# A cross-interaction tower on one core: a fifth split unit per layer, and another order of look-ups, rest product and evacuations

## The diff under test

One more plain unit of layers 1 and 2 becomes a "D" unit, so that a layer has three plain, three "S" and two "D" units; in the last chunk's layer 2 the "D" units are "S" units, as before. The split ring has six places in place of five. The rest product of chunk c + 1 is made after the first unit of layer 1, and its load no longer waits for layer 0's products. The look-ups of a chunk are issued in batches of two, three and three: after layer 2's remainders, after layer 1's remainders, and after the rest's remainder. ScalarE evacuates layer 0's h tile later, after the fourth of five high parts of layer 2, and the kept half after the fifth; the dense parts are made at other places.

```diff
-KINDS = "PPSSPSDP"
+KINDS = "PPSDSSDP"
 SPLIT_UNITS = [k for k in range(UNITS) if KINDS[k] != "P"]
 PLAIN_UNITS = [k for k in range(UNITS) if KINDS[k] == "P"]
 SPLITS = len(SPLIT_UNITS)
...
 PLAIN_RING = 4
 WHOLE_RING = 3
 PSUM_RING = 1
-SPLIT_RING = 5
+SPLIT_RING = 6
 LAG = 2
 LOW_LAG = 3
 XREP_PARTS = 2
...
                 sp.wait_ge(x0_stored[c % 2], 32 * (c // 2 + 1))
                 if c:
                     sp.wait_ge(rest_made, c)
-                    sp.wait_ge(plain_made, plain_no[0, c - 1, UNITS0 - 1] + 1)
                 at = x0_dram[c]
                 n = cols[c]
...
                                    ap=[[n * step, count] for step, count in dims] + [[1, n]])
                 sp.dma_start(rest_rot[:, :, 0:n], window(0, (1, FIELDS), (FIELDS // 2, 2))).then_inc(rest_loaded, 16)
+                if c:
+                    sp.wait_ge(plain_made, plain_no[0, c - 1, UNITS0 - 1] + 1)
                 sp.dma_start(rows_of(rot[:], 0, 1, n), window(0, (1, FIELDS), (0, QUARTER))).then_inc(rot_loaded[0], 16)
                 for k in range(UNITS0):
                     sp.dma_start(rows_of(rot[:], 1 + UNIT * k, UNIT, n),
...
                     in_offset=bass.IndirectOffsetOnAxis(ap=idx[:, first_lookup[c] + q:first_lookup[c] + q + 1], axis=0),
                 ).then_inc(rows_gathered[u], 16)
+            def gather_part(c, part):
+                first = (0, lookups[c] // 4, lookups[c] * 5 // 8, lookups[c])
+                for q in range(first[part], first[part + 1]):
+                    gather(c, q)
             def make_rest_low(c):
                 pool.wait_ge(rest_high, 3 * c + 1)
                 n = cols[c]
...
                 for q in range(lookups[c]):
                     gather(c, q)
             make_rest_low(0)
-            for q in range(lookups[2] // 2):
-                gather(2, q)
+            gather_part(2, 0)
             for c in range(chunks):
                 make_lows(1, c)
+                if c + 2 < chunks:
+                    gather_part(c + 2, 1)
                 if c + 1 < chunks:
                     make_rest_low(c + 1)
                 else:
                     make_top1_low()
                 if c + 2 < chunks:
-                    for q in range(lookups[c + 2] // 2, lookups[c + 2]):
-                        gather(c + 2, q)
+                    gather_part(c + 2, 2)
                 make_lows(2, c)
                 if c + 3 < chunks:
-                    for q in range(lookups[c + 3] // 2):
-                        gather(c + 3, q)
+                    gather_part(c + 3, 0)
         @block.vector
         def _(dve):
...
                     if layer == 1 and k < UNITS // TURNS and k % per == 0:
                         dve.wait_ge(xrep_loaded[c % 2][k // per], 16 * QUARTER * (c // 2 + 1))
                     make_unit(layer, c, k)
+                    if layer == 1 and k == 0 and 0 < c < chunks - 1:
+                        make_rest(c + 1)
                     if k >= LAG and kind_of(layer, c, k - LAG, chunks) == "D":
                         make_low(layer, c, k - LAG)
                 for k in range(UNITS - LAG, UNITS):
...
             make_layer0(0)
             for c in range(chunks):
                 make_layer(1, c)
+                if c == 0:
+                    make_rest(1)
                 if c + 1 < chunks:
-                    make_rest(c + 1)
                     make_layer0(c + 1)
                 if c:
                     sum_kept01(c - 1)
                     sum_kept2(c - 1)
-                if c == 3:
-                    make_dense_low()
                 if c + 1 == chunks:
                     make_sums_low(first_sample[c])
                 make_layer(2, c)
+                if c == 3:
+                    make_dense_low()
             sum_kept01(chunks - 1)
             sum_kept2(chunks - 1)
             dve.wait_ge(score_acc, 1)
...
                     round_high(rest_parts[FIELDS * part:FIELDS * (part + 1), 0:cols[c]],
                                rest_whole[:, 0:cols[c]]).then_inc(rest_high, 1)
-            def evacuate(layer, c):
+            def evacuate_h(layer, c):
                 n = cols[c]
                 acc = y_of(layer, c)
                 if layer == 0:
...
                 bias = bias_sb[up, layer:layer + 1]
                 for at in (0, HALF):
                     relu(h[layer][0][at:at + HALF, 0:n], acc[up, 0:n], bias).then_inc(h_ready[layer][0], 1)
+            def evacuate_kept(layer, c):
+                n = cols[c]
+                acc = y_of(layer, c)
+                up = slice(HALF, P)
+                bias = bias_sb[up, layer:layer + 1]
                 if layer == 0:
                     if c >= 2:
...
                                w_whole[layer][:, j, :, :]).then_inc(w_high_ready, 1)
             act.wait_ge(bias_loaded, 16)
             make_rest_high(0, (0, 1, 2))
-            evacuate(0, 0)
+            evacuate_h(0, 0)
+            evacuate_kept(0, 0)
             for c in range(chunks):
                 turn_h(0, c)
                 for j, k in enumerate(SPLIT_UNITS):
...
                         evacuate2(c - 1)
                     if j == 2 and c + 1 == chunks:
                         make_top1_high()
+                if c == 2:
+                    make_dense_high()
                 if c + 1 < chunks:
                     make_rest_high(c + 1, (0, 1, 2))
                 else:
                     make_sums_high(c)
-                evacuate(1, c)
-                if c == 2:
-                    make_dense_high()
+                evacuate_h(1, c)
+                evacuate_kept(1, c)
                 turn_h(1, c)
                 for j, k in enumerate(SPLIT_UNITS):
                     make_high(2, c, k)
-                    if j == 1 and c + 1 < chunks:
-                        evacuate(0, c + 1)
+                    if j == SPLITS - 2 and c + 1 < chunks:
+                        evacuate_h(0, c + 1)
+                if c + 1 < chunks:
+                    evacuate_kept(0, c + 1)
             evacuate2(chunks - 1)
             act.wait_ge(top_loaded, 16 * 5)
             for t in range(tiles1):
```

## What the kernel has to compute

```python
e = stack([tbl_f[ids[:, f]] for f in range(32)], axis=1)       # 512 x 32 x 16
h = e; xs = []
for W, b in ((W0, b0), (W1, b1), (W2, b2)):
    z = (e[:, :, None, :] * h[:, None, :, :]).reshape(B, F * G, E)
    y = relu(einsum('oc,bce->boe', W, z) + b[None, :, None])   # 128 channels
    keep, h = (y[:, :64], y[:, 64:]) if not last else (y, y)
    xs.append(keep)
z = concatenate(xs, axis=1).sum(axis=2)                         # 512 x 256
h = relu(concatenate([z, dense_ctx], axis=1) @ W_top1 + b_top1)
y = relu(h @ W_top2 + b_top2) @ W_top3
```

## Where the time went without the edit

| what | value |
|---|---|
| three executions | 510.0, 511.4, 512.08 us |
| the profiled execution, its time and its span | 511.02 us, 509.2 us |
| TensorE (PE) busy | 476.2 us, 94% of the span |
| VectorE (DVE) busy | 442.5 us, 87% |
| GpSimd (POOL) busy | 397.4 us, 78% |
| ScalarE (ACT) busy | 329.5 us, 65% |
| TensorE waits that the trace names, 60 to 470 us | 0.5 us in all |
| VectorE remainder from PSUM (L435), x31 | 38.0 us, mean 1225 ns |
| GpSimd remainders of the last chunk's layer 2, x4, from 483.09 us | 9.41 us |

### Profiler output for the unedited kernel

One profiled execution on the slowest core, in us unless ns is written; L12 is line 12 of the kernel. 1 busy time (PEld: TensorE's weight loads), 2 busy tenths in 40 slices (PEclk: granted clock), 3 DMA queues, 4 the chain that ended last, 5 costly groups with the idle time before them and its releaser, 6 DMA issues.

```text
span 509.2 us, 4725 instructions
## 1 busy us (share of the span) xinstructions
PE 476.2 (94%) x1488; PEld 278.6 (55%) x1488; DVE 442.5 (87%) x384; ACT 329.5 (65%) x454; POOL 397.4 (78%) x248
## 2 busy tenths in 40 slices
PE   0079999999999999999999999999999999999997
PEld 0025665645556565656556565656566665656763
DVE  2259999998999999999999999999999999988730
ACT  2246859497585859587585859486675859587622
POOL 6738888879888888979888888979798888647360
PEclk9999999999999999999999999999999999999999
DMA  6679572909256371918265481907364462902000
GB/s 219 160 156 259 146 170 65 225 13 232 51 147 143 104 189 39 242 21 230 54 167 125 114 179 54 232 18 212 72 194 96 137 154 66 224 0 84 0 0 1
DMA packets 24379, 63.56 MB, mean 125 GB/s; under 512 B 6497, under 2 KB 11841, under 8 KB 20258
## 3 DMA queue, kind: packets, MB, share of 16 engines
q1 hardware_dynamic: 20258, 62.20, 47.4%
q0 software_dynamic: 4096, 1.06, 2.1%
HBM read 61.66 MB, written 1.57 MB: 124 GB/s over the span
## 4 chain that ended last, share of the span: by engine, by line
PE 85%; DVE 5%; ACT 3%; issue 3%; DMA 2%; POOL 1%; SPq 0%; DVEq 0%; ACTq 0%
PE y L570 39%; PE y L560 11%; PE y L547 11%; PE y L549 11%; PE y L532 10%; DVE z_plain L408 2%; POOL gathered L324 1%; DMA rot<-x_rows 1%; DVE z_whole L408 1%; DVE z_plain L399 1%; PE h1a L640 1%; ACT h0a L652 1%; PE h1b L640 1%; PE y L538 1%; ACT z_high L655 1%
## 5 line engine op out<-in xcount | busy, mean ns | idle before, releaser
L342 POOL TENSOR_TENSOR z_low<-z_whole,z_high 128x1024 fp32r<-128x1024 f32 x97 | 229.3, 2396 | 38.4 <-ACT z_high L655 38.2
L570 PE MATMUL y<-z_plain,w_plain 128*128 128x512 f32 x512 | 235.4, 592 | 3.0 <-DVE z_plain L408 3.0
L324 POOL DMA_INDIRECT gathered<-table,idx x128 | 123.3, 964 | 34.7 <-issue 32.8
L570 PEld LDWEIGHTS y<-z_plain,w_plain 128*128 128x128 f32 x512 | 96.6, 189 | 91.6 <-issue 84.0
L655 ACT ACTIVATE z_high<-z_whole 128x1024 fp32r<-128x1024 f32 x97 | 100.9, 1054 | 48.8 <-DVE z_whole L408 47.2
L547 PE MATMUL y<-z_high,w_high 128*128 128x512 f32 x256 | 123.5, 482 | 0.6 <-ACT z_high L655 0.3
L549 PE MATMUL y<-z_high,w_low 128*128 128x512 f32 x256 | 100.4, 392 | 0.0
L560 PE MATMUL y<-z_low,w_high 128*128 128x512 f32 x256 | 87.6, 444 | 0.0
L532 PE MATMUL y<-z_plain,w_sb 128*128 128x512 f32 x128 | 59.0, 604 | 26.3 <-DVE z_plain L399 26.3
L655 ACT ACTIVATE rest_parts<-rest_whole 32x512 fp32r<-32x512 f32 x48 | 30.2, 629 | 72.9 <-DVE rest_whole L389 72.1
L547 PEld LDWEIGHTS y<-z_high,w_high 128*128 128x128 f32 x256 | 48.1, 188 | 29.4 <-ACT z_high L655 13.9
(11 more groups left out here) (80 smaller groups left out, 440.9 us busy)
## 6 DMA issues: line engine op xcount, KB each, us to landing
xrep<-x_rows SPq DMA_DIRECT2D x128, 256.0 KB, 9.3
rot<-x_rows SPq DMA_DIRECT2D x32, 512.0 KB, 6.2
rot<-x_rows SPq DMA_DIRECT2D x16, 256.0 KB, 3.1
gathered<-table,idx POOLq DMA_INDIRECT x128, 4.7
rest_rot<-x_rows SPq DMA_DIRECT2D x16, 128.0 KB, 2.1
z_whole<-w SPq DMA_DIRECT2D x2, 512.0 KB, 5.5
w_plain<-w SPq DMA_DIRECT2D x2, 512.0 KB, 6.3
x_rows<-gathered SPq DMA_DIRECT2D x16, 64.0 KB, 1.5
```

The lines of the kernel that those rows point to most:

```text
L324: nc.gpsimd.indirect_dma_start(out=gathered[:, u, q * EMB:(q + 1) * EMB], out_offset=None, in_=table, in_offset=bass.IndirectOffsetOnAxis( ...
L342: nc.gpsimd.tensor_tensor(out=z_low[:, no % SPLIT_RING, :, 0:n], in0=z_whole[:, whole_no[layer, c, k] % WHOLE_RING, :, 0:n], in1=z_high[:, ...
L570: last = nc.tensor.matmul(y_of(layer, c)[:, 0:cols[c]], w_plain[layer][:, j, t, :], z_plain[:, no % PLAIN_RING, t, 0:cols[c]], start=k + t ...
```

## On the chip

Slower: a run takes 1.0% more time than it did.

The changed kernel took 517.32 us (median of eight executions, 514.93 to 518.44), the kernel before 511.74 us (eight executions): the ratio is 1.010, with a 95% interval of 1.0077 to 1.0122. The change made the kernel about 5.6 us slower. The profiled execution took 517.47 us, its span 515.7 us; that of the kernel before had a span of 509.2 us.

A forecast was written before the change was run, and what follows sets the result against it. TensorE, busy 94% of the span, was taken to bound the chunks: 511.4 us less 10.9 us saved, plus 2.5 us for the last layer's end and small waits, gave 503 us, range 499 to 511.

The forecast's parts named there:

- TensorE's saving: Layers 1 and 2: a split unit takes 1.38 us against 1.72 us plain; 32 units save 10.9 us if TensorE stays fed.
- the term for small waits: TensorE's waits for high parts and h, as VectorE has little slack: some 1 to 2 us off the gain.
- sums of busy time: Per chunk after the change: VectorE about 27 us, its load hardly changed, against about 27.7 us of TensorE.
- The rest product behaved as forecast: On VectorE, moved behind layer 1's first unit: some 0.6 us in place of 3.04 us; 15 give back 36 us.
- The prediction's strongest way to a slower kernel: Moved rest product meets GpSimd's slipped remainders; VectorE carries 29.4 us a chunk, about 528 us; chance of slower 0.11.
- The last layer's fifth remainder on GpSimd: Last layer 2: GpSimd makes five remainders, not four, which should show about 1 us.

## Afterwards

### Why the prediction was wrong

The prediction was 503 us: 10.9 us less work on TensorE, and 2.5 us back for the end of the last layer and for small waits. The kernel took 517.32 us, 5.6 us more than before.

The main cause of the slowdown: the chunk is set by a ring of waits, a chain that comes back to where it began once a chunk, which no engine's busy time shows. It goes from the hidden channels of layer 1 (the tile h1a) being ready, through VectorE's products up to unit 6, the last split unit, of the next layer 1, ScalarE's rounding of that unit, and TensorE's remaining products of the layer, to ScalarE's next evacuation. In the changed kernel it takes 21.4 + 1.2 + 4.7 + 1.4 = 28.7 us, and that is the chunk, although TensorE has only 27.8 us of work in it (the 28.49 us of before, less 0.34 us for each of two units) and VectorE 27.6 us. What shows it: with TensorE's order alone altered, so that it multiplies three units' remainders ahead of unit 6 in place of one, in both layers, and has 0.92 us less to do behind it, the kernel took 509.75 us, where the change took 517.32 us, and the chunk fell to 28.17 us. With the same in layer 2 only it took 515.55 us, the chunk stayed at 28.7 us, and the wait moved to unit 6 of layer 1.

- TensorE's saving, 0.34 us for each unit split and 10.9 us in all, was right as work: in the stretch from 60 to 460 us it was busy 391 us instead of 399 us. None of it arrived. Over fourteen chunks its work fell by about 9.5 us (28 units at 0.34 us) and the time rose by 1.9 us, so that some 11.4 us of waiting is new, 0.8 us a chunk.
- The step of the prediction that failed is the term for small waits, "some 1 to 2 us", since VectorE has little slack. It set sums of busy time beside each other, about 27 us for VectorE and 27.7 us for TensorE, and took the difference for slack. Both sums were nearly right. But VectorE cannot start a layer before TensorE has ended the one in front, and for the 7.3 us that ScalarE, TensorE and ScalarE again need behind its product of unit 6, VectorE has only 6.2 us of other work; the other 1.1 us it waits, in thirteen of fourteen chunks. Where 1 to 2 us had been allowed, the new waits of TensorE came to some 11.4 us.
- The ring was there before, with room: VectorE's part of it was 18.9 us (250.19 to 269.07), and unit 6 was rounded at 270.13, about 3 us before TensorE took it up:

```profile
250.19 2.35 DVE L408 TENSOR_TENSOR z_plain<-xrep,h1a 128x1024 f32<-128x1024 f32 x2 [0.52 <-ACT h1a L652]
...
267.85 1.22 DVE L408 TENSOR_TENSOR z_psum<-xrep,h0b 128x1024 f32<-128x1024 f32 x1
...
269.10 1.03 ACT L655 ACTIVATE z_high<-z_psum 128x1024 fp32r<-128x1024 f32 x1
...
273.10 0.39 PE L547 MATMUL y<-z_high,w_high 128*128 128x512 f32 x1
```

The change put three more instructions into it: the remainders of the new split unit in two layers, and the rest product, which had stood behind unit 6 in the shadow of TensorE's products. That made 21.4 us, and no room.
- The rest product behaved as forecast, 717 ns in place of 3041 ns, 37 us given back. In the trace before it ended 0.55 us after GpSimd's remainders whenever it started among them; moved, it meets none from the fourth chunk on and takes 0.67 us. The Trainium skill's page "SBUF — State Buffer", section "Who interferes with whom", has a rule for it: a VectorE instruction with two inputs in SBUF contends with a GpSimd instruction that reads SBUF, one with at most one such input, outside the modes that take two ports, does not. The traces agree: the products with h, which lies in PSUM, take 1.21 us with or without GpSimd beside them, while layer 0's products, both inputs in SBUF, rose from 2.34 to 2.77 us for two, now that GpSimd's last remainder reaches 0.56 us into them (276.69 to 277.25), and to 3.84 us when the rest's remainder was put beside them.
- The prediction's strongest way to a slower kernel was the wrong one: that the moved rest product would meet GpSimd's remainders again. It did not. A kernel with the fifth unit and no moves does meet them, and took 529.93 us, close to the 528 us named for that case; its chunk was 29.5 us, 1.0 us more than before, where the 29.4 us that the prediction names would have been 0.9 us more, not "over 1 us".
- The last layer's fifth remainder on GpSimd cost TensorE 0.38 us of waiting, less than the 1 us allowed. Not foreseen was the start, where the first 53 us took 2.3 us longer: TensorE waited 2.0 us for rounded units in the first layer 1, and the rest's remainder, behind three look-ups, held it 1.2 us more; it had begun 1.3 us earlier. The moves alone, without the fifth unit, took 513.54 us beside 512.28 us, and in their trace, too, the rest's matmul of the first chunk starts 3.96 us after layer 0's products, 3.03 us before.

What stays open: how far the kernel could fall with the next limit gone too. With TensorE's order altered in both layers the rest's remainder, behind three look-ups, ends last in the chunk that was read. In front of the look-ups it meets layer 0's products: with that, and TensorE's order altered in layer 2 alone, the kernel took 520.25 us. A third place was not tried.

### What to carry to other kernels

When the busiest engine gets less to do, look not only at the other engines' sums but at the longest ring of waits that closes once per stage, and add up the instructions on it one by one: where it is longer than any engine's work, as here 28.7 us against 27.8 us, its length and no busy share is the floor of the stage. An instruction moved to where it runs faster may have moved from beside that ring into it. Where two paths of the ring tie, removing one wait shows nothing; the wait just appears at the other, so take away both before dropping the theory.

### What the runs showed of the hardware that was not expected

A look-up issued by GpSimd took 0.94 us as a rule, but 1.77 us in each chunk where it was issued while VectorE made layer 0's products from SBUF, and 3.50 us in the first chunk. So VectorE's products seem to hold up the issue of look-ups too, not only GpSimd's arithmetic; no run here took the products away to prove it. The rest's remainder on GpSimd took 2.66 us before, beside layer 0's products from SBUF, and 1.28 us once VectorE worked from PSUM beside it.
